# Later layer norms on ScalarE, the head mask through PSUM, three biases added by GpSimd, and a new order of the tail

**Profiler page.** How to read it: one execution, slowest core, us unless ns; L and a number is a source line. 1 busy time by engine, 2 the same in 40 slices (tenths; PEclk the granted TensorE clock), 3 DMA queues, 4 the chain that set the end, 5 groups by cost and what they waited for, 6 DMA issues and landing times.

```text
span 366.2 us, 5500 instructions
## 1 busy us (share of the span) xinstructions
PE 338.2 (92%) x1933; PEld 149.9 (41%) x1933; DVE 295.7 (81%) x483; ACT 257.2 (70%) x445; POOL 107.4 (29%) x105
## 2 busy tenths in 40 slices
...
GB/s 215 288 77 128 176 111 58 59 118 66 109 2 1 2 0 3 0 3 0 3 1 1 2 1 2 0 2 0 0 3 1 2 0 0 0 0 2 1 51 65
DMA packets 14670, 14.19 MB, mean 39 GB/s; under 512 B 5235, under 2 KB 12979, under 8 KB 14454
## 3 DMA queue, kind: packets, MB, share of 16 engines
...
q0 software_dynamic: 256, 0.52, 0.8%
...
...
## 4 chain that ended last, share of the span: by engine, by line
PE 69%; DVE 17%; ACT 6%; issue 5%; POOL 1%; ACTq 0%; POOLq 0%; DVEq 0%
PE ps L1362 18%; PE ps L1348 16%; PE ps L1325 7%; PE ps L1491 5%; DVE mx L1043 5%; PE ps L1503 5%; PE ps L1277 4%; DVE s_wide L1148 3%; PE ps L1476 3%; PE ps L1307 2%; PE ps L1538 2%; DVE pack L1135 2%; PE ps L1266 1%; PE ps L1248 1%; PE ps L1452 1%
## 5 line engine op out<-in xcount | busy, mean ns | idle before, releaser
L851 ACT ACTIVATE pbuf<-ps,exp_scale 128x512 f32<-128x512 f32 x256 | 156.3, 693 | 14.0 <-PE ps L1348 9.3
L1043 DVE TENSOR_REDUCE mx<-ps 128x1 f32<-128x1024 f32 x128 | 150.3, 1219 | 10.1 <-PE ps L1325 6.7
L1348 PE MATMUL ps<-pack 64*128 64x512 f16 x256 | 87.6, 387 | 1.8 <-ACT pbuf L851 1.0
L1362 PE MATMUL ps<-pbuf,v_slot 128*32 128x512 f32 x512 | 69.1, 611 | 1.1 <-ACT parts L836 1.1
L1348 PEld LDWEIGHTS ps<-pack 64*128 64x128 f16 x256 | 23.3, 94 | 85.8 <-ACT pbuf L851 63.1
L715 POOL TENSOR_TENSOR pbuf<-wT 128x1024 f32<-128x1024 f32 (+3 forms) x32 | 48.5, 1540 | 19.0 <-DVE s_wide L1148 12.8
L1325 PE MATMUL ps<-pack 64*128 64x512 f16 x128 | 48.9, 385 | 5.1 <-DVE mx L1043 4.8
L1325 PE MATMUL ps<-parts,pack 64*128 64x512 f16 x128 | 49.9, 395 | 0.0
L664 POOL TENSOR_TENSOR rstd<-rstd,minus_half 128x2 f32<-128x2 f32 x16 | 11.6, 725 | 91.6 <-DVE rstd L962 91.4
L684 POOL COPY v_slot<-v_sb 128x512 f32<-128x512 f32 x8 | 4.9, 613 | 113.1 <-PE ps L1362 91.6
L1135 DVE SCALAR_TENSOR_TENSOR pack<-ps,g_unit,pack 128x512 f16<-128x512 f32 (+1 forms) x40 | 24.7, 639 | 12.6 <-ACT pack L904 12.6
...
## 6 DMA issues: line engine op xcount, KB each, us to landing
...
```

Source lines behind the costliest of these rows:

```text
L851: act.activation(pbuf[:, c % 2, j, :], ps[:, b, :], ACT.Exp, scale=exp_scale[:, 0:1]).then_inc(drained[b], 1)
L1043: dve.tensor_reduce(mx[:, par, k:k + 1], ps[:, b:b + 2, :].rearrange("p b k -> p (b k)"), AX_X, ALU.max) \
L1348: pe.matmul(ps[:, b, :], k_group[0:ROWS, at, j, P * c:P * c + P].rearrange("p g t -> p (g t)"), q_rows[0:ROWS, at, qh, j, :].rearrange("p ...
L1362: ins = pe.matmul(ps[32 * j:32 * j + 32, PV_BANK, :], v_slot[:, qh, c, j, :], pbuf[:, c % 2, j, :], start=(c == 0), stop=(c == TT - 1))
```

**Starting point.**

- median of 3 runs: 369.71 us (368.64 to 370.3)
- profiled execution: 368.04 us, span 366.2 us
- mean granted TensorE clock: 0.967 of full speed
- TensorE busy: 338.2 us (92%)
- VectorE busy: 295.7 us (81%)
- ScalarE busy: 257.2 us (70%)
- GpSimd busy: 107.4 us (29%)

**Task.**

```python
x = L0_attn_a_x                                   # (1, 1024, 256) f32
x = x + _L0_attn_a_ref(_layernorm(x), Wq, bq, ..., Wo, bo, Bo, Ao)
x = x + _L0_ffn_ref(_layernorm(x), w1, b1, w2, b2)
x = x + _L0_attn_b_ref(_layernorm(x), Wqkv, bqkv, Wout, bout)
x = x + _L0_ffn_ref(_layernorm(x), w1, b1, w2, b2)

def _L0_attn_b_ref(x, Wqkv, bqkv, Wout, bout):     # x: (1, 1024, 256)
    qkv = einsum('bsm,mhd->bshd', x, Wqkv) + bqkv
    q, k, v = split(qkv, 3, axis=-1)               # (1, 1024, 16 heads, 16)
...
    # 'sequence' axis of the flash loop is the head axis: 16 rows, one block
    scores = where(tril == 0, -1e9, q @ k^T / sqrt(16));  w = softmax(scores)
    # the output contracts k and v separately: sum of w times sum of v
    return einsum('bshd,hdm->bsm', attn, Wout) + bout

def _L0_ffn_ref(x, w1, b1, w2, b2):
    h = gelu(x @ ternary(w1)^T + b1)
    return h @ ternary(w2)^T + b2
```

**Change tried.** The layer norms of blocks 2 to 4 (k = 1, 2, 3) are formed by ScalarE as `Identity(rstd * x + offset)`; VectorE writes `less_mean = -mean`, GpSimd multiplies it with `rstd`. The causal mask of the head scores no longer comes from the SBUF tile `causal`: it lies beside the summed bias in one row, and the matmul that put the bias into the bank of "vs" now spans 64 columns and brings the mask into PSUM as well. Biases bo, b2 and bout are loaded broadcast to 128 partitions, and GpSimd adds them to `x_res` pair by pair; the matmuls that added them are gone. The adds of bo stand ahead of the tail. The order of the tail is another one, with `bias` events in it.

```diff
-BIAS_AT = {"qk": 0, "bo": 512, "b2": 768, "bout": 1024, "bv": 1280}
-BIAS_COLS = 1536
+BIAS_AT = {"qk": 0, "bv": 512}
+BIAS_COLS = 768
...
 TAIL_ORDER = (
-    ('exp', 4), ('w', 0), ('exp', 5), ('score', 3), ('exp', 6), ('w', 1), ('score', 4), ('score', 5), ('exp', 7), ('score', 6),
+    ('exp', 4), ('exp', 5), ('exp', 6), ('w', 0), ('w', 1), ('exp', 7), ('score', 3), ('div', 0), ('exp', 8), ('score', 4),
...
-    ('g_lo', 1, 2, 6), ('y_part', 1, 2, 3), ('g_lo', 1, 2, 7), ('res_pair', 1, 2), ('g_hi', 1, 2, 6), ('res_pair', 1, 3),
-    ('y', 1, 2), ('y_part', 1, 2, 4), ('g_hi', 1, 2, 7), ('y_part', 1, 2, 5), ('y', 1, 3),
+    ('y', 1, 2), ('g_lo', 1, 2, 2), ('g_hi', 1, 2, 7), ('g_lo', 1, 2, 3), ('y_part', 1, 2, 4), ('g_lo', 1, 2, 4),
+    ('y_part', 1, 2, 5), ('g_lo', 1, 2, 5), ('g_lo', 1, 2, 6), ('g_lo', 1, 2, 7), ('res_pair', 1, 2), ('y', 1, 3),
+    ('res_pair', 1, 3),
 )
...
+        beside_b_vsum = sb("beside_b_vsum", [1, 4 * HD])
+        b_vsum = beside_b_vsum[:, 0:HD]
+        causal = beside_b_vsum[:, 3 * HD:4 * HD].rearrange("o (i j) -> o i j", i=4)
...
+        bo_all = sb("bo_all", [P, D])
+        b2_all = w_nat[:, O_, 0, :]
+        bout_all = w_nat[:, O_, 1, :]
...
 # GpSimd
                 pool.tensor_tensor(rstd[:, 2 * p:2 * p + 2], rstd[:, 2 * p:2 * p + 2], minus_half[:, :], ALU.pow) \
                     .then_inc(rstd_ready, 1)
+                if k:
+                    pool.wait_ge(rstd_ready, number["var", k, p] + 1)
+                    pair = slice(2 * p, 2 * p + 2)
+                    pool.tensor_tensor(offset[:, pair], less_mean[:, pair], rstd[:, pair], ALU.mult).then_inc(offset_ready, 1)
...
+            def add_bias(k, p):
+
+                if k:
+                    pool.wait_ge(later_xn_ready, number["norm", k, p] - PAIRS + 1)
+                tile = (bo_all[:, :], b2_all, bout_all, b2_all)[k]
+                pair = x_res[:, 2 * p:2 * p + 2, :]
+                pool.tensor_tensor(pair, pair, tile.unsqueeze(1).broadcast_to([P, 2, D]), ALU.add).then_inc(biased, 1)
+
+            pool.wait_ge(bo_in, 16)
+            pool.wait_ge(xn_ready, PAIRS)
+            for p in range(PAIRS):
+                add_bias(0, p)
+            pool.wait_ge(later_bias_in, 32)
...
 # ScalarE
+            def normalise(k, p):
+
+                n = number["norm", k, p]
+                act.wait_ge(offset_ready, number["var", k, p] - PAIRS + 1)
+                is_filled(act, ("lnt", *norms[n - 2][1:]))
+                for i in (0, 1):
+                    t = 2 * p + i
+                    ins = act.activation(xn[:, n % 2, i, :], x_res[:, t, :], ACT.Identity, bias=offset[:, t:t + 1],
+                                         scale=rstd[:, t:t + 1])
+                ins.then_inc(later_xn_ready, 1)
...
 # VectorE
+                if k:
+                    dve.tensor_scalar(less_mean[:, 2 * p:2 * p + 2], mv[:, 2 * p:2 * p + 2, 0], -1.0, None, ALU.mult)
...
             def residual(r, t, key):
                 src = is_filled(dve, key)
+                dve.wait_ge(biased, t // 2 + 1 if r == 0 else PAIRS + number["bias", r, t // 2] + 1)
...
-                link(dve.tensor_tensor(diag, diag, causal[:, :, :].unsqueeze(1).broadcast_to([P, QUADS, 4, 4]), ALU.add))
+                mask = beside_v_sum(t, 3).rearrange("p (i j) -> p i j", i=4)
+                link(dve.tensor_tensor(diag, diag, mask.unsqueeze(1).broadcast_to([P, QUADS, 4, 4]), ALU.add))
...
 # TensorE
-                add_bias(out, "bo" if which == "a" else "bout")
                 for c in range(DC):
-                    ins = pe.matmul(out, oT[:, number["o", which, t] % 2, c, :], w[:, c, :], start=False,
+                    ins = pe.matmul(out, oT[:, number["o", which, t] % 2, c, :], w[:, c, :], start=(c == 0),
                                     stop=(c == DC - 1))
...
-
-                        at = BIAS_AT["b2"]
-                        pe.matmul(to_fill(pe, ("y", r, p)).rearrange("p (t d) -> p t d", t=2), onesb[0:NPART, 0:P],
-                                  bias_rows[:, at:at + D].unsqueeze(1).broadcast_to([NPART, 2, D]), start=True, stop=False)
+                        to_fill(pe, ("y", r, p))
                     add_hidden(r, p, f)
...
-                out = to_fill(pe, key)[:, 0:HD]
-                pe.matmul(out, ones[0:1, :], b_vsum[:, :], start=True, stop=False)
+                bank_of_t = to_fill(pe, key)
+                pe.matmul(bank_of_t[:, 0:4 * HD], ones[0:1, :], beside_b_vsum[:, :], start=True, stop=False)
+                out = bank_of_t[:, 0:HD]
```

More of the change, by code:

```diff
@@ L140 @@
[L140 to L187, removed]
@@ L188 @@
-    ('gelu', 1, 0, 5), ('sum', 6, 0), ('g_lo', 1, 0, 3), ('sum', 7, 1), ('prod', 7, 0), ('exp_heads', 6), ('h', 1, 0, 5),
-    ('vs', 7), ('soft', 6), ('bo_y', 5), ('y_part', 1, 0, 2), ('g_lo', 1, 0, 4), ('g_hi', 1, 0, 5), ('y_part', 1, 0, 3),
-    ('wv', 6), ('sum', 7, 0), ('soft', 7), ('exp_heads', 7), ('y_part', 1, 0, 4), ('o_out', 'b', 6), ('g_lo', 1, 0, 5),
-    ('gelu', 1, 0, 6), ('res', 2, 5), ('o', 'b', 6), ('var', 3, 2), ('gelu', 1, 0, 7), ('wv', 7), ('h', 1, 0, 6),
-    ('h', 1, 0, 7), ('bo_y', 6), ('o', 'b', 7), ('norm', 3, 2), ('y_part', 1, 0, 5), ('g_lo', 1, 0, 6), ('lnt', 3, 2),
@@ L193 @@
-    ('g_lo', 1, 0, 7), ('bo_y', 7), ('g_hi', 1, 0, 6), ('o_out', 'b', 7), ('res', 2, 6), ('y', 1, 0), ('x_rest', 3, 2),
-    ('g_hi', 1, 0, 7), ('h', 1, 1, 0), ('h', 1, 1, 1), ('lnt_out', 3, 2), ('gelu', 1, 1, 0), ('g_hi', 1, 1, 0), ('y', 1, 1),
-    ('gelu', 1, 1, 1), ('h', 1, 1, 2), ('h', 1, 1, 3), ('res', 2, 7), ('var', 3, 3), ('res_pair', 1, 0), ('h', 1, 1, 4),
-    ('g_hi', 1, 1, 1), ('gelu', 1, 1, 2), ('y_part', 1, 1, 0), ('gelu', 1, 1, 3), ('g_lo', 1, 1, 0), ('norm', 3, 3),
-    ('h', 1, 1, 5), ('g_hi', 1, 1, 2), ('g_hi', 1, 1, 3), ('gelu', 1, 1, 4), ('g_lo', 1, 1, 1), ('lnt', 3, 3),
@@ L198 @@
-    ('g_hi', 1, 1, 4), ('lnt_out', 3, 3), ('h', 1, 1, 6), ('gelu', 1, 1, 5), ('g_lo', 1, 1, 2), ('gelu', 1, 1, 6),
-    ('h', 1, 1, 7), ('gelu', 1, 1, 7), ('y_part', 1, 1, 1), ('g_lo', 1, 1, 3), ('x_rest', 3, 3), ('g_lo', 1, 1, 4),
-    ('y_part', 1, 1, 2), ('g_lo', 1, 1, 5), ('y_part', 1, 1, 3), ('g_hi', 1, 1, 5), ('g_lo', 1, 1, 6), ('g_hi', 1, 1, 6),
-    ('h', 1, 2, 0), ('y_part', 1, 1, 4), ('g_lo', 1, 1, 7), ('h', 1, 2, 1), ('res_pair', 1, 1), ('h', 1, 2, 2),
-    ('g_hi', 1, 1, 7), ('g_lo', 1, 2, 0), ('gelu', 1, 2, 0), ('gelu', 1, 2, 1), ('g_hi', 1, 2, 0), ('h', 1, 2, 3),
@@ new lines @@
+    ('ao_t', 3), ('score', 12), ('ao_y', 0), ('var', 1, 0), ('o_out', 'a', 2), ('o', 'a', 1), ('score', 13), ('pv', 2),
+    ('exp', 15), ('score', 14), ('score', 15), ('score', 16), ('o', 'a', 2), ('o_out', 'a', 3), ('exp', 16), ('ao_y', 1),
+    ('o', 'a', 3), ('score', 17), ('score', 18), ('ao_y', 2), ('res', 0, 2), ('exp', 17), ('score', 19), ('res', 0, 3),
+    ('ao_y', 3), ('pv', 3), ('var', 1, 1), ('score', 20), ('bias', 1, 0), ('score', 21), ('score', 22), ('w', 2), ('exp', 18),
+    ('exp', 19), ('x_rest', 1, 0), ('score', 23), ('norm', 1, 0), ('exp', 20), ('lnt', 1, 0), ('score', 24), ('exp', 21),
@@ new lines @@
+    ('w', 3), ('x_rest', 1, 1), ('exp', 22), ('pv', 4), ('lnt_out', 1, 0), ('lnt', 1, 1), ('norm', 1, 1), ('score', 25),
+    ('score', 26), ('exp', 23), ('exp', 24), ('lnt_out', 1, 1), ('pv', 5), ('exp', 25), ('g_lo', 0, 0, 0), ('score', 27),
+    ('exp', 26), ('exp', 27), ('score', 28), ('exp', 28), ('h', 0, 0, 0), ('score', 29), ('exp', 29), ('exp', 30),
+    ('score', 30), ('h', 0, 0, 1), ('bias', 1, 1), ('score', 31), ('pv', 6), ('pv', 7), ('h', 0, 0, 2), ('h', 0, 0, 3),
+    ('h', 0, 0, 4), ('g_lo', 0, 0, 1), ('h', 0, 0, 5), ('exp', 31), ('g_lo', 0, 0, 2), ('h', 0, 0, 6), ('h', 0, 0, 7),
@@ new lines @@
+    ('g_lo', 0, 0, 3), ('gelu', 0, 0, 0), ('pv_out',), ('gelu', 0, 0, 1), ('g_hi', 0, 0, 0), ('y_part', 0, 0, 0),
+    ('g_hi', 0, 0, 1), ('g_lo', 0, 0, 4), ('gelu', 0, 0, 2), ('ao_t', 4), ('gelu', 0, 0, 3), ('g_lo', 0, 0, 5),
+    ('g_hi', 0, 0, 2), ('gelu', 0, 0, 4), ('y_part', 0, 0, 1), ('g_lo', 0, 0, 6), ('g_hi', 0, 0, 3), ('gelu', 0, 0, 5),
+    ('g_lo', 0, 0, 7), ('y_part', 0, 0, 2), ('gelu', 0, 0, 6), ('g_hi', 0, 0, 4), ('g_hi', 0, 0, 5), ('y_part', 0, 0, 3),
+    ('div', 4), ('g_hi', 0, 0, 6), ('div', 5), ('y_part', 0, 0, 4), ('res_pair', 0, 0), ('gelu', 0, 0, 7), ('ao_t', 5),
@@ new lines @@
+    ('y_part', 0, 0, 5), ('g_hi', 0, 0, 7), ('div', 6), ('y', 0, 0), ('ao_t', 6), ('o_out', 'a', 4), ('o', 'a', 4),
+    ('var', 2, 0), ('div', 7), ('ao_t', 7), ('bias', 2, 0), ('o', 'a', 5), ('y', 0, 1), ('o_out', 'a', 5), ('ao_y', 4),
+    ('o', 'a', 6), ('res_pair', 0, 1), ('ao_y', 5), ('o', 'a', 7), ('o_out', 'a', 6), ('ao_y', 6), ('res', 0, 4),
+    ('norm', 2, 0), ('o_out', 'a', 7), ('lnt_out', 2, 0), ('var', 2, 1), ('lnt', 2, 0), ('ao_y', 7), ('qk', 0), ('lnt', 2, 1),
+    ('qk', 1), ('res', 0, 5), ('norm', 2, 1), ('lnt', 1, 2), ('lnt', 1, 3), ('norm', 1, 2), ('res', 0, 6), ('var', 1, 2),
@@ new lines @@
```

(57 more changed lines are left out.)

57 lines of the change are left out of this document (30 added, 27 removed).

**Effect.** The edit saved 3.2% of the run time.

| | before | after |
|---|---|---|
| median | 369.92 us (368.64 to 370.3) | 356.47 us (355.61 to 359.33) |
| profiled execution | 368.04 us, span 366.2 us | 356.57 us, span 354.8 us |
| mean granted TensorE clock | 0.967 | 0.976 |
| TensorE / VectorE busy | 338.2 / 295.7 us | 328.0 / 281.7 us |
| ScalarE / GpSimd busy | 257.2 / 107.4 us | 264.0 / 128.7 us |

The ratio is 0.9682, with a 95% interval of 0.9646 to 0.9719: 13.4 us less.

A forecast was written before the change was run, and what follows sets the result against it. The prediction took VectorE to bound most of the tail's middle and TensorE other stretches: 9 us from VectorE plus 3.5 from TensorE minus 4 given back, 8.5 us less, so 361 us, range 353 to 368.

The forecast's parts named there:

- VectorE bounds the middle, and loses about 14 us, 9 of them on the chain: Tail, 261 to 343 us: VectorE, nearly always busy at 270 to 295 us, loses about 14 us, perhaps 9 on the chain.
- Part of the norm's 638 ns is contention with GpSimd: Tail: 22 VectorE norms take 13.1 us; single ones stretch to over 1 us while GpSimd works, contention that goes with them.
- the 3.5 us that were forecast: Tail: eight mask adds on VectorE, 5.5 us, fall to about a third with one operand in PSUM, 3.5 us less.
- the prediction had 2.5: Tail: twelve small less_mean operations on VectorE give back some 2.5 us of its savings.
- The norms on ScalarE and the adds on GpSimd take 4 us back: Tail: 24 norms on ScalarE, about 10 us, and twelve GpSimd adds, about 15 us, together cost 4 us of the gain.
- the prediction had 3.5 us before any deduction: Stretches that TensorE bounds: bias matmuls of 5.9 us together are removed, some 3.5 us gained there.
- The new order can add or take a few: Tail: the changed order of operations may shift the 8.5 us gain by a few us either way.
- The way to the other side: Tail: norms queue behind gelu, adds behind products; later norms come about 1 us later each, ending at 372 us; slower: 0.07.

**Why the prediction was right, and where it missed.**

The forecast was 361 us, 353 to 368, faster. Measured: 356.47 us. Direction and range hold; of the 13.4 us gained it foresaw 8.5. It had the work that goes right and the part of the order wrong.

**The main cause.** The change takes 12.65 us of VectorE's busy time out of the part behind the last attention product (107.98 to 95.33 us), and the new order lets the rest of the kernel follow: that part shrinks by 12.2 us, and VectorE's idle time in it stays at 24 us. Neither half does it alone. With norms and bias adds placed where the trace of the kernel with that order shows that they would begin, the new operations in the old order took 366.96 us (ratio 0.9960), the old operations in the new order 371.25 us (1.0079), both together 356.47 us (0.9682). In the old order VectorE had as little work (95.55 us) but idled 32.3 us; the old operations in the new order left it idle for only 23.5 us but gave it 109.77 us of work. The chain that ended last says the same. Summed by engine behind the last attention product, VectorE has about 44 us of it before and 28 after, ScalarE 13 and 16. With the new operations in the old order VectorE has 28 us too, but ScalarE has 30; with the old operations in the new order VectorE has 65. Each half was tried with one placement by this rule, so the split between order and placement is not exact.

**"VectorE bounds the middle, and loses about 14 us, 9 of them on the chain."** The mechanism was right. VectorE lost 14.0 us in all (295.7 to 281.7 us), 12.65 of them behind the last attention product; the exact hit has luck in it, as the norms and the mask were each a little larger and less_mean took more. The 9 was too small: in the new order nearly all of the busy time that went came out of the span. Two kernels, the changed one with idle operations added on VectorE, show how VectorE's time counts there. 24 reductions more, none of them held, made 366.43 us; the same number in the norm's form, held by GpSimd, 373.53 us, with 10.2 us more in that group. Not all of it is VectorE's own: in the first, TensorE's granted clock behind the last attention product was 0.91, and 0.96 without the added operations.

**"Part of the norm's 638 ns is contention with GpSimd."** Right, and larger than the mean suggests. Of 24 norms before, the median took 409 ns and the longest 2409. The durations of the last 22 sum to 22 x 0.638 = 14.0 us, of which 22 x 0.409 = 9.0 us are their own and 5.0 us are holding, nearly all in two pairs, which took 2.31 and 4.21 us in place of 0.73. The mask adds lost another 5.5 - 1.7 = 3.8 us of holding, close to the 3.5 us that were forecast (a third of their time was left: 692 to 218 ns). At the price that the two kernels with idle operations give, 7.7 us for 10.2 us held, those 8.8 us are worth an estimated 6 to 7 us. A part is given back: the small less_mean is held as well, up to 1471 ns, so that twelve took 4.1 us where the prediction had 2.5. With the mask alone back in SBUF its adds took 5.3 us again and the kernel 358.53 us, too close to 356.47 to price it.

**"The norms on ScalarE and the adds on GpSimd take 4 us back."** This term failed for the adds. With the biases alone back as matmuls the kernel took 361.53 us, 4.3 us more by the ratios; so exchanging bias matmuls for GpSimd adds is a net gain of that size, where the prediction had 3.5 us before any deduction. GpSimd's twelve adds took 15.2 us, as forecast (15), but they hardly hold VectorE up: it is busy 281.7 us with them and 280.7 us without. Of what is left on VectorE behind the last attention product only less_mean shows holding (169 ns at the median, 1471 at most); the mask add takes 220 and at most 222 ns, the residual add 420 and at most 426. The norms took ScalarE 13.1 us, not 10, in an engine that still idles; with them alone back on VectorE the kernel took 375.56 us. That figure is more than their price, since VectorE also stood 6.3 us waiting for rstd at the places that I gave them; what the norms on ScalarE cost is not shown. The parts do not add up either: the norms' 18 us by the ratios alone are more than the whole gain.

**"The new order can add or take a few."** This failed most. With the same new operations, three orders gave 356.47, 366.96 and 379.69 us. The first differs from the second in the whole order, the second from the third only in where norms and bias adds stand. So the order with its placement is worth 10 us and more, over twice the price of the biases (4.3 us), and one that is sound under one split of the work is poor under another. What in the order does it stays partly open. A visible piece: GpSimd's products waited 12.8 us for VectorE to free a buffer before, and not at all after; but with the new operations in the old order, placed by the trace, they waited no more than 2.5 us of that kind (1.1 for the 512-column form, 1.4 for the 256-column one), and that kernel was still 10 us slower than after.

**The way to the other side** that was named, norms queueing behind gelu on ScalarE and adds behind products on GpSimd, up to 372 us, did not come true with the new order: ScalarE stood idle for 9.0 us in front of the norms, waiting for GpSimd's offset. A wrong placement of the norms can end there: the same operations with norms squeezed in ahead of the transposes' emptying took 379.69 us. That queueing behind gelu was the reason is not shown.
